# An online softmax over edge visits: each visit's own maxima in its exponents, one stored state per node

## The edit

A visit's exponents use `-cmax`, the visit's own maxima, and no longer the running ones. The merge with the running state comes later. `dve_factor` takes the new maxima and two differences, ScalarE raises both to factors in one instruction, and `dve_sums` scales the visit's part with one factor and the old sums with the other. Sums and maxima of two heads lie side by side in one row of 132 numbers, in one tensor, with one load and one store (two transfers each, one for each half of the partitions). The load goes to `state` and the result to `state_out`. The sync engine issues the transfers for edges one visit further ahead, after the state's load. TensorE spreads the score rows 0 and 1, then the destinations of both halves, then rows 2 and 3, then the sources. ScalarE computes the factors at the end of a visit.

```diff
@@ -185,12 +187,11 @@
         fold = carve(HH * 2 * WJ, BF16).rearrange("p (j i n) -> p j i n", j=2, i=HH)
         dcol_c = carve(T)
         z_e = carve(T * HEADS)
-        cmax = carve(HH)
-        m_w = carve(HH)
+        cmax = [carve(HH) for _ in range(2)]
         m_neg = carve(HEADS, BF16)
-        m_n = carve(HH)
-        m_d = carve(HH)
-        m_s = [carve(HH) for _ in range(2)]
+        m_d = carve(2 * HH)
+        m_s = carve(2 * HH)
+        part = carve(HH * SLOT)
 
         at[0] = 0
         ht = carve(KD * NT * P).rearrange("p (k c) -> p k c", k=KD)
@@ -262,8 +263,7 @@
         Z_BANK = 5
         xl_dram = nc.dram_tensor("xl_rows", (NT * P, XW), F32, kind="Internal").ap()
         xr_dram = nc.dram_tensor("xr_rows", (ROWS, 3 * HID), BF16, kind="Internal").ap()
-        acc_dram = nc.dram_tensor("acc_rows", (ROWS, SUMS), F32, kind="Internal").ap()
-        m_dram = nc.dram_tensor("max_rows", (ROWS, HEADS), F32, kind="Internal").ap()
+        state_dram = nc.dram_tensor("state_rows", (2, ROWS, ST), F32, kind="Internal").ap()
         comp_dram = nc.dram_tensor("comp_rows", (NT, P, COMP), F32, kind="Internal").ap()
 
 
@@ -403,14 +401,14 @@
             def turn(i, n):
                 at = [Visit(u, U * i + u, i) for u in range(U)]
                 at += [Visit(u, U * i + U + u, i + 1) for u in range(n)]
-                at += [None] * (2 if n == 0 else 0)
+                at += [None] * (3 if n == 0 else 0)
                 for u in range(U if n else U - 1):
-                    both(at[u + 1], at[u], at[u + 2], at[u + 3])
+                    both(at[u + 1], at[u], at[u + 2], at[u + 3], at[u + 4])
                 return at[U - 1]
 
-            front(Visit(0, 0, 0), Visit(1, 1, 0), Visit(2, 2, 0))
+            front(Visit(0, 0, 0), Visit(1, 1, 0), Visit(2, 2, 0), Visit(3, 3, 0))
             with eng.Fori(0, later) as i:
-                turn(i, 3)
+                turn(i, U)
             last(turn(later, 0))
 
         def run_experts(eng, first, both, last, started=0):
@@ -486,69 +484,57 @@
                 sp.dma_start(xr_w[u][0:WN, :, :].rearrange("p s n -> p (s n)"), xr_dram[bass.ds(b, WN), 0:2 * HID]).then_inc(xr_in[u], 16)
                 sp.dma_start(xr_w[u][WN:P, 0, :], xr_dram[bass.ds(b, WN), 2 * HID:3 * HID]).then_inc(xr_in[u], 16)
 
-            def halves(dram, b, w):
-                return [dram[bass.ds(b, WN), a * w:(a + 1) * w] for a in range(2)]
-
-            def load_maxima(b):
-                for a, rows in enumerate(halves(m_dram, b, HH)):
-                    sp.dma_start(m_w[a * WN:(a + 1) * WN, :], rows).then_inc(m_in, 16)
-
-            def store_maxima(v, b):
-                sp.wait_ge(m_ready, v + 1)
+            def rows_at(b):
+                return [state_dram[a, bass.ds(b, WN), :] for a in range(2)]
+
+            def load_state(b):
+                for a, rows in enumerate(rows_at(b)):
+                    sp.dma_start(state[a * WN:(a + 1) * WN, :], rows).then_inc(state_in, 16)
+
+            def store_state(v, b):
+                sp.wait_ge(state_ready, v + 2)
                 sp.sem_inc(sp_turn, 1)
-                for a, rows in enumerate(halves(m_dram, b, HH)):
-                    sp.dma_start(rows, m_n[a * WN:(a + 1) * WN, :]).then_inc(m_out, 16)
-
-            def load_sums(b):
-                for a, rows in enumerate(halves(acc_dram, b, HH * SLOT)):
-                    sp.dma_start(acc_w[a * WN:(a + 1) * WN, :], rows).then_inc(acc_in, 16)
-
-            def store_sums(v, b):
-                sp.wait_ge(acc_ready, v + 2)
-                sp.sem_inc(sp_turn, 1)
-                for a, rows in enumerate(halves(acc_dram, b, HH * SLOT)):
-                    sp.dma_start(rows, acc_w[a * WN:(a + 1) * WN, :]).then_inc(acc_out, 16)
-
-            def sp_front(at, after, then):
+                for a, rows in enumerate(rows_at(b)):
+                    sp.dma_start(rows, state_out[a * WN:(a + 1) * WN, :]).then_inc(state_stored, 16)
+
+            def sp_front(at, after, then, far):
                 sp_edges(at)
-                sp.dma_start(m_dram.rearrange("(t p) h -> p t h", p=P), m_all).then_inc(m_out, 16)
-                sp.dma_start(acc_dram.rearrange("(t p) n -> p t n", p=P), acc_all.rearrange("p t h s -> p t (h s)")).then_inc(acc_out, 16)
-                sp.wait_ge(m_out, 16)
-                load_maxima(base_of(sp, 0))
-                sp.wait_ge(acc_out, 16)
+                for a in range(2):
+                    rows = state_dram[a, :, :].rearrange("(t p) s -> p t s", p=P)
+                    sp.dma_start(rows[:, :, 0:HH * SLOT], acc_all[:, :, a * HH:(a + 1) * HH, :].rearrange("p t h s -> p t (h s)")).then_inc(state_stored, 16)
+                    sp.dma_start(rows[:, :, HH * SLOT:ST], m_all[:, :, a * HH:(a + 1) * HH]).then_inc(state_stored, 16)
                 sp_edges(after)
                 sp_edges(then)
-
-
-            def sp_both(at, before, after, then):
-                if then is not None:
-                    sp_edges(then)
-                b_sum, b_before, b = base_of(sp, before.v - 1), base_of(sp, before.v), base_of(sp, at.v)
-                store_maxima(before.v, b_before)
-                sp.wait_ge(m_out, 32 * before.v + 48)
+                sp_edges(far)
+                sp.wait_ge(state_stored, 64)
+
+
+            def sp_both(at, before, after, then, far):
+                b_out, b_in = base_of(sp, before.v - 1), base_of(sp, before.v)
+                store_state(before.v - 1, b_out)
+                sp.wait_ge(state_stored, 32 * before.v + 96)
                 sp.sem_inc(sp_turn, 1)
-                load_maxima(b)
-                store_sums(before.v - 1, b_sum)
-                sp.wait_ge(acc_out, 32 * before.v + 48)
+                load_state(b_in)
+                if far is not None:
+                    sp_edges(far)
+
+            def sp_last(at):
+                b_out, b_in = base_of(sp, at.v - 1), base_of(sp, at.v)
+                store_state(at.v - 1, b_out)
+                sp.wait_ge(state_stored, 32 * at.v + 96)
                 sp.sem_inc(sp_turn, 1)
-                load_sums(b_before)
-
-            def sp_last(at):
-                b_sum, b = base_of(sp, at.v - 1), base_of(sp, at.v)
-                store_sums(at.v - 1, b_sum)
-                sp.wait_ge(acc_out, 32 * at.v + 48)
+                load_state(b_in)
+                store_state(at.v, b_in)
+                sp.wait_ge(state_stored, 32 * at.v + 128)
                 sp.sem_inc(sp_turn, 1)
-                load_sums(b)
-                store_sums(at.v, b)
-                sp.wait_ge(acc_out, 32 * at.v + 80)
-                sp.sem_inc(sp_turn, 1)
-
-            with nc.allow_non_contiguous_dma(reason="two numbers of a node"):
+
+            with nc.allow_non_contiguous_dma(reason="rows of a node"):
                 run_visits(sp, sp_front, sp_both, sp_last)
             phase(sp, 2)
             for g in range(NG):
-                sp.dma_start(acc_all[:, 2 * g:2 * g + 2, :, :].rearrange("p t h s -> p t (h s)"),
-                             acc_dram[2 * g * P:(2 * g + 2) * P, :].rearrange("(t p) n -> p t n", p=P)).then_inc(acc_back[g], 16)
+                for a in range(2):
+                    sp.dma_start(acc_all[:, 2 * g:2 * g + 2, a * HH:(a + 1) * HH, :].rearrange("p t h s -> p t (h s)"),
+                                 state_dram[a, 2 * g * P:(2 * g + 2) * P, 0:HH * SLOT].rearrange("(t p) n -> p t n", p=P)).then_inc(acc_back[g], 16)
             sp.dma_start(wq_s, wq_t.rearrange("(k p) n -> p k n", p=P)).then_inc(fw2_in, 16)
             sp.dma_start(wg_s, wg_t.rearrange("(k p) n -> p k n", p=P)).then_inc(fw2_in, 16)
             sp.dma_start(wu_s, wu_t.rearrange("(k p) n -> p k n", p=P)).then_inc(fw2_in, 16)
@@ -679,9 +665,9 @@
                     act.wait_ge(bc_ps, NJ * v + j + 1)
                     act.activation(score_r[:, j, :, :].rearrange("p i n -> p (i n)"), banks(ROW_BANK[j]), ACT.Copy).then_inc(bc_copied, 1)
 
-            def act_factor(par, v):
+            def act_factor(v):
                 act.wait_ge(m_ready, v + 1)
-                act.activation(m_s[par], m_d, ACT.Exp).then_inc(ms_ready, 1)
+                act.activation(m_s, m_d, ACT.Exp).then_inc(ms_ready, 1)
 
             def act_weights(v):
                 act.wait_ge(z_ready, v + 1)
@@ -704,19 +690,19 @@
                 act_relu(after.v, 0)
                 act_relu(after.v, 1)
 
-            def act_both(at, before, after, then):
+            def act_both(at, before, after, then, far):
                 act_scores(at.par, at.v)
-                act_factor(before.par, before.v)
                 act_weights(before.v)
                 act_rows(at.v)
                 if after is not None:
                     act_mask(after)
                     act_relu(after.v, 0)
                     act_relu(after.v, 1)
+                act_factor(before.v)
 
             def act_last(at):
-                act_factor(at.par, at.v)
                 act_weights(at.v)
```

(73 more changed lines are left out.)

## What the kernel has to compute

```python
    src = jnp.concatenate([edge_index[0], loop])      # 40000 edges and one self loop per node
    dst = jnp.concatenate([edge_index[1], loop])
    xl = (x @ Wl).reshape(n, H, D)
    xr = (x @ Wr).reshape(n, H, D)
    msg = xl[src] + xr[dst]
    act = jnp.where(msg > 0, msg, NEG_SLOPE * msg)
    e = jnp.einsum('ehd,hd->eh', act, att)
    m = jax.ops.segment_max(e, dst, num_segments=n)
    p = jnp.exp(e - m[dst])
    denom = jax.ops.segment_sum(p, dst, num_segments=n)
    alpha = p / (denom[dst] + 1e-16)
    out = jax.ops.segment_sum(alpha[..., None] * xl[src], dst, num_segments=n)
```

## Baseline

| what | value |
|---|---|
| time, median of 3 (lowest to highest) | 1902.07 us (1899.01 to 1903.76) |
| profiled execution, its own time | 1898.03 us |
| its span | 1896.2 us |
| TensorE busy | 1549.4 us, 82% |
| VectorE busy | 1109.1 us, 58% |
| ScalarE busy | 393.8 us, 21% |
| GpSimd busy | 433.0 us, 23% |
| from 500 to 700 us: TensorE busy, granted clock | 139.82 us of 200, 0.76 |

### Its profile

How to read it: one execution, slowest core, us unless ns; L and a number is a source line. 1 busy time by engine, 2 the same in 40 slices (tenths; PEclk the granted TensorE clock), 3 DMA queues, 4 the chain that set the end, 5 groups by cost and what they waited for, 6 DMA issues and landing times.

```text
span 1896.2 us, 27246 instructions
## 1 busy us (share of the span) xinstructions
PE 1549.4 (82%) x8466; PEld 1018.8 (54%) x8510; DVE 1109.1 (58%) x3243; ACT 393.8 (21%) x628; POOL 433.0 (23%) x421
## 2 busy tenths in 40 slices
PE   4836777777666677676578999999899999999997
PEld 2623444444343444343346787786567667766764
DVE  6643444454444454443363676776868668668764
ACT  0103333333233333232122121211011000000000
POOL 0015555555555555554000000000000000000000
PEclk9977777777777777777689999999999999999999
DMA  5046554454554544446321000015112212111031
GB/s 176 0 118 145 106 105 103 102 108 104 97 104 106 100 105 105 100 104 90 126 90 45 25 12 25 25 57 183 51 50 82 82 50 82 38 50 47 31 111 46
DMA packets 99023, 155.73 MB, mean 82 GB/s; under 512 B 40540, under 2 KB 65244, under 8 KB 98976
## 3 DMA queue, kind: packets, MB, share of 16 engines
q0 software_dynamic: 21120, 63.66, 16.8%
q1 hardware_dynamic: 77856, 91.48, 15.5%
HBM read 136.03 MB, written 19.04 MB: 82 GB/s over the span
## 4 chain that ended last, share of the span: by engine, by line
PE 45%; DVE 2%; issue 1%; PEld 1%; ACT 1%; DMA 0%; DVEq 0%; PEldq 0%; ACTq 0%; SPq 0%
PE ps L1586 14%; PE ps L1568 13%; PE ps L1529 11%; PE ps L1551 3%; PE ps L1496 2%; PE ps L1538 1%; PE ps L1577 1%; DVE arena L1264 1%; DVE arena L1272 1%; PEld ps L1568 0%; PE ps L1505 0%; PEld ps L1551 0%; ACT arena L734 0%; DMA slot<-acc_rows 0%; DVE xs L1130 0%
## 5 line engine op out<-in xcount | busy, mean ns | idle before, releaser
L1586 PE MATMUL ps<-slot,arena 128*128 128x512 f32 x480 | 212.2, 600 | 5.3 <-DVE arena L1284 2.9
L611 POOL DMA_INDIRECT slot<-xl_rows,arena x176 | 202.0, 1148 | 51.3 <-issue 48.7
L611 POOL DMA_INDIRECT arena<-xl_rows,arena x176 | 197.9, 1124 | 51.8 <-issue 50.1
L1568 PE MATMUL ps<-arena,slot 128*128 (+2 forms) x960 | 206.6, 376 | 2.9 <-ACT arena L785 2.9
L1568 PEld LDWEIGHTS ps<-arena,slot 128*128 128x128 f32 x960 | 182.4, 191 | 23.7 <-issue 3.7
L1431 PE MATMUL ps<-ident,arena 128*128 128x16 f32 x176 | 40.5, 348 | 182.2 <-DVE arena L1041 182.2
L1264 DVE SCALAR_TENSOR_TENSOR arena<-arena 128x128 f32<-128x128 f32 x640 | 171.5, 346 | 12.7 <-DMA arena<-comp_rows 8.5
L1376 PE MATMUL ps<-arena 128*128 128x512 bf16 x308 | 136.0, 585 | 39.5 <-DVE arena L1022 26.9
L1586 PEld LDWEIGHTS ps<-slot,arena 128*128 128x128 f32 x480 | 92.4, 193 | 116.1 <-issue 112.4
L1431 PEld LDWEIGHTS ps<-ident,arena 128*128 128x128 f32 x176 | 35.9, 286 | 204.6 <-DVE arena L1041 202.9
L1272 DVE SCALAR_TENSOR_TENSOR arena<-arena 128x128 f32<-128x128 f32 x480 | 136.8, 347 | 9.3 <-issue 0.5
(11 more groups left out here) (240 smaller groups left out, 2248.2 us busy)
## 6 DMA issues: line engine op xcount, KB each, us to landing
arena<-comp_rows SPq DMA_DIRECT2D x40, 576.5 KB, 3.7
arena<-in_dst SPq DMA_DIRECT2D x44, 512.0 KB
slot<-in_down_t POOLq DMA_DIRECT2D x3, 2048.0 KB, 8.6
slot<-in_up POOLq DMA_DIRECT2D x3, 2048.0 KB, 10.2
comp_rows<-arena SPq DMA_DIRECT2D x10, 576.5 KB, 2.9
xs<-in_x SPq DMA_DIRECT2D x4, 1024.0 KB, 10.7
out<-xs SPq DMA_DIRECT2D x4, 1024.0 KB
acc_rows<-arena SPq DMA_DIRECT2D x90, 32.5 KB
```

The lines of the kernel that those rows point to most:

```text
L611: pool.indirect_dma_start(gath[u][:, t, :], None, xl_dram[:, :], bass.IndirectOffsetOnAxis(ap=idx[u][:, t:t + 1], axis=0)).then_inc(g_in[u ...
L1568: last = pe.matmul(banks(6, 2)[:, j * GT:j * GT + n], dn_s[q][:, k, j * P:(j + 1) * P], hg[:, k, :], start=(k == 0), stop=(k == KD - 1))
L1586: last = pe.matmul(banks(2 + 2 * i + n), v_t[:, b, i * P:(i + 1) * P], up_s[q][:, b, n * 512:(n + 1) * 512], start=(b == 0), stop=(b == EB ...
```

## On the chip

Change in run time: -11.8%.

The changed kernel takes 1678.09 us (median of 3, 1676.5 to 1679.31) against 1902.07 us before. The ratio is 0.8824, with a 95% interval of 0.8802 to 0.8845. The profiled span is 1676.1 us with a mean granted clock of 0.937; before it was 1896.2 us and 0.874.

A forecast was written before the change was run, and what follows sets the result against it. The sync queue's two round trips bound the kernel before; afterwards a 14 us ring and TensorE's 13.7 us give 14.8 us a visit against 18.2. 44 x 3.4 = 150 us saved gives 1752 us, range 1700 to 1815 (8 in 10).

The forecast's parts named there:

- the dropped trip: Sync engine's queue, edge stage: one of two memory round trips per visit (5.6 and 3.2 us) goes, with its issues.
- Own maxima in the exponents: Exponents, edge stage: state taken out of them, so TensorE waits for the load only indirectly; no size of its own.
- the ring: State's chain from visit to visit: store, load, merge, maxima, sums, store; about 14 us.
- a store's trip of 4.5 us: Ring's first term: the merged state's store, put at 4.5 us, between the two trips measured before.
- a landing of 4.5: Ring's second term: the state load's landing, put at about the same as the store's trip, 4.5 us.
- 4.8 us of VectorE: Ring's VectorE part: merge 1 us, folds with the 0.69 us reduction 2.5, scaled sums 1.3.
- The prediction's other count of the queue: Sync queue per visit after the change: 11.6 us with the shorter trip left, 14.0 with the longer.
- TensorE's own work: TensorE in the edge stage: 18.2 - 4.5 = 13.7 us a visit, little less at a better clock.
- two chains that meet once a visit: Edge stage: ring and TensorE's work, nearly equal in length, together give about 14.8 us a visit.
- a visit before as 18.2 us: Edge stage of the kernel before: one visit every 18.2 us, from 22 visits in 400 us.
- the predicted 150: Whole kernel: 44 visits save 44 x 3.4 = 150 us.
- a way to a slower kernel: Store and load 6 us each, ring and TensorE's chain add up: visit 18.5 us or more, about 1915 us; slower 0.04.

## Looking back

### Why the prediction had the cause right and the size too small

**The main cause.** The gain is the second round trip to memory that the sync engine's queue no longer makes in each visit. The queue stored the running maxima, waited, loaded them, and then did the same for the running sums, all in order. It waited 5.3 us a visit for its own stores and never for an engine, and the edges' transfers stood behind those waits. With a second trip put back into the changed kernel's queue, of data that nobody reads, the kernel took 1890.35 us, 0.99 of the kernel before on the same chip. With only the sums' trip left out of the kernel before, it took 1676.59 us, against 1678.09 us of the change. The prediction named this queue as the limit and the dropped trip as the cause, and that step held. Two other parts of the change are ruled out as its source: TensorE's new order (1679.63 us with the former one), and the edges' transfers issued one visit further ahead, which the slow one of these two kernels has and the fast one has not.

The Trainium skill, in "DMA: Bandwidth & Descriptors", section "Two DMAs through the same engine are not ordered", says that the issuing engine must wait for the first transfer's semaphore before it issues one that depends on it. So the waits can't be dropped while the state goes through memory; what can be dropped is a whole trip. The kernels here all keep that wait, and none shows what would happen without it.

**Own maxima in the exponents.** The prediction gave this no time of its own, and no time for it was found: the kernel that kept the running maxima in the exponents, with one trip fewer, was as fast, and the one with own maxima and two trips gained 1.4% at most, by the end of its interval. Its part is another one. As soon as the exponents don't need the running maxima, these can be merged as late as the sums, and one row can carry both.

**First step that failed: the ring was put at 14 us.** The ring is what one visit's state hands to the next: store, wait, load, merge, maxima, sums, and the next store. The prediction added a store's trip of 4.5 us, a landing of 4.5, and 4.8 us of VectorE between the landing and the next store. In a visit of the changed kernel, from its store at 509.16 to the next at 519.73 us, the trip took 3.3 us, VectorE began the merge 3.2 us after the load's issue without waiting for it, and then needed 3.7 us up to the end of the sums: 10.6 us with 0.4 us up to the next store. So the trip was put 1.2 us too long, the landing 1.3 and VectorE's part 0.7. The merge and the last of the sums in that visit:

```profile
515.66 0.15 DVE L1033 TENSOR_TENSOR arena<-arena 128x2 f32<-128x2 f32 x1
...
518.87 0.48 DVE L1069 SCALAR_TENSOR_TENSOR arena<-arena 128x65 f32<-128x65 f32 x2
```

The 4.5 us for the trip came from the middle between the maxima's 5.6 us and the sums' 3.2 us. But the merged row of 132 numbers is like the sums' row of 130, not like the maxima's 2 numbers. The queue's waits sort them that way: 80.7 / 23 = 3.5 us for stores of 8 bytes a row, 42.1 / 23 = 1.8 us for 520 bytes (both in the kernel before), and 43.4 / 25 = 1.7 us for 528 bytes in the changed one. The row to take was the one of the same shape. The prediction's other count of the queue, 11.6 us with the longer of the two trips dropped, was nearer to the 10.6 us measured, but it was not used.

By the Trainium skill, "DMA: Bandwidth & Descriptors", section "Anatomy of one DMA — SWDGE (gpsimd) path", a transfer has a nearly constant cost of about 2.0 us, most of it the confirmation that the last byte has landed. It says so of transfers that GpSimd issues. The waits of 1.7 and 1.8 us for the sync engine's large rows come near it, and the 3.5 us for rows of 8 bytes do not.

**Second step that failed: TensorE's own work was put at 13.7 us, "little less at a better clock".** That number was the visit before less its wait, so it was TensorE at a granted clock of 0.76, a mean between its two levels of 1.2 and 2.4 GHz. In the changed kernel the granted clock from 300 to 600 us is 0.93, and TensorE's visit less its waits for gathered rows is 12.0 - 2.3 = 9.7 us. Its busy time fell as well, from 213.08 / 17 = 12.5 us to 241.27 / 25 = 9.7 us a visit, with the same work: the 128x512 products took 380 ns each instead of 579. With the 4.5 us stand before the exponents gone, the granted clock was higher; with the unread trip back in the queue TensorE stood for 97.7 us of 300 and the granted clock was 0.76 again. The share of the gain that is the clock's alone was not isolated, but it is not the bound in the changed kernel.

The Trainium skill, "TensorE: Matmul & The Clock Gate", section "What's actually happening", has it that the array is throttled by default and that activity releases it. These runs agree: the two kernels in which TensorE stood 4.4 and 5.4 us a visit before the exponents show 0.76, the changed one 0.93.

**A step that was missing: GpSimd.** The prediction named two chains that meet once a visit, the ring of the state and TensorE's own work, and put the visit at 14.8 us because of them. Both are shorter than the eight gathers of a visit, which fill GpSimd in the changed kernel: 302 us of gathers and the gaps between them in a window of 300 us. That is the visit of 12.1 us. The trace of before already had this price: GpSimd's mean gather of 1.14 us and 0.3 us up to the next, eight times, with 0.5 us of other work, are 12.0 us a visit. Against a ring of 14 us it would have changed nothing; against the ring of 10.6 us it is what caps the gain. With a ninth gather the kernel took 1725.59 us, with seven 1618.88 us, so the time moves with the gathers both ways. Just below them, at 10.6 to 10.8 us, lies the sync queue once more.

**The sum put right.** The prediction took a visit before as 18.2 us, from 22 visits in 400 us, though it shared out the waits among 23. The trace has the sums of 23 visits in that stretch, 17.8 us apart, and 17.3 us over the whole stage. That error made the predicted gain larger, and the two chains put too long made it smaller by more. With 17.3 us before and 12.1 instead of 14.8 after, 43 x 5.15 = 222 us stand in place of the predicted 150. The prediction also named a way to a slower kernel, in which store and load take 6 us each and add up with TensorE's chain. It did not come: the store's trip took 3.3 us, and the load had landed before VectorE asked for it in half of the visits.

### What to carry to other kernels

Where small state goes through memory and back, look at the waits of the queue that moves it: if it waits only for its own transfers and never for an engine, suspect its serial program as the limit, and test it by putting a trip in or taking one out. Here one trip was worth over 200 us, and TensorE's order nothing that could be measured. Size a new transfer by the row of the same shape, and size an engine's chain at the clock it will have once it no longer stands still. Then list every engine's time per visit, the issuing of gathers included, since the next limit is the largest of them and not the one that the change was about.

### What was not expected of the hardware

- Stores of 64 rows of 8 bytes to a half kept the queue waiting 3.5 us on average, stores of 520 or 528 bytes a row 1.8 and 1.7 us, in the same stage beside the same gathers. The smaller transfer was the slower one. In the kernel with the unread trip put back the two stand side by side: 64.9 us of waits for 18 of the 8-byte stores, 23.9 us for 17 of the large ones. There the large store follows the edges' transfers and the small one the state's load; in the kernel before it is the other way round. So the place in the queue does not explain it.
- A gather's time on GpSimd is not fixed. Its mean was 1.16 us with eight gathers a visit and 1.08 us for the same eight with a ninth behind them; the shortest took 0.94 us in both. It goes with what VectorE does meanwhile. From 300 to 600 us of the changed kernel, 136 gathers overlap one of VectorE's six large element-by-element instructions (lines 1006, 1008, 1017, 1020, 1049 and 1057) and take 1.26 us in the mean; the 66 others take 0.95 us. In the kernel before it is 1.29 us for 80 and 0.95 us for 55, with nine gathers 1.20 us for 124 and 0.95 us for 86. Two gathers of the changed kernel, and the product on VectorE that the first of them falls into:

```profile
510.33 1.86 POOL L597 DMA_INDIRECT slot<-xl_rows,arena  x1 [0.30 <-issue]
518.03 0.95 POOL L597 DMA_INDIRECT slot<-xl_rows,arena  x1 [0.30 <-issue]
510.15 2.36 DVE L1049 TENSOR_TENSOR arena<-arena 128x1024 f32<-128x1024 f32 x2 [0.32 <-ACT arena L674]
```

  At 0.95 us each, eight gathers would ask for 8 x 0.21 = 1.7 us less of a visit, an estimate from these means. No run changes VectorE's work alone, so this is a correlation and not a shown cause.
